# Gate scores of an eight-core vision chain from a shifted-parity map, with four shifts in place of nine

**Profile.** The page is one execution under the profiler, slowest core; times in us unless marked ns, Lnnn a source line. Parts: engine busy times, 40 slices in busy tenths (PEclk is TensorE's granted clock), DMA queues, the critical chain, the costliest instruction groups (busy, mean ns, idle before and its releaser), DMA issues.

```text
span 135.2 us, 3965 instructions; the slowest of 8 cores (134.2 to 135.2 us)
## 1 busy us (share of the span) xinstructions
PE 125.9 (93%) x1700; PEld 75.2 (56%) x1700; DVE 87.9 (65%) x215; ACT 71.1 (53%) x139; POOL 34.4 (25%) x52
## 2 busy tenths in 40 slices
PE   6989798999999999999999989999898999899980
PEld 4757786676544444444438855663386564355530
DVE  6499703267730465785857475968886964979951
ACT  4776640168765879784845072721404924786400
POOL 8867910000000000000002897000691005320000
PEclk9999999999999999999999999999999999999999
DMA  4897300008193000000000000000000000405001
GB/s 127 181 279 219 72 5 0 5 0 204 39 277 96 0 0 0 0 0 0 5 0 5 0 5 0 0 5 0 0 0 0 7 5 0 115 9 121 5 0 59
DMA packets 3841, 6.23 MB, mean 46 GB/s; under 512 B 752, under 2 KB 2608, under 8 KB 3824
## 3 DMA queue, kind: packets, MB, share of 16 engines
q1 hardware_dynamic: 3600, 5.58, 15.3%
q0 software_dynamic: 192, 0.40, 1.2%
q10 hardware_dynamic: 32, 0.01, 0.0%
HBM read 4.98 MB, written 0.20 MB: 38 GB/s over the span
## 4 chain that ended last, share of the span: by engine, by line
PE 85%; DVE 7%; ACT 3%; issue 2%; DVEq 0%
PE psum L817 26%; PE psum L1086 8%; PE psum L622 6%; PE psum L610 5%; PE psum L920 3%; PE psum L971 3%; PE psum L827 3%; PE psum L1042 3%; PE psum L752 2%; PE psum L1178 2%; PE psum L1131 2%; PE psum L953 2%; PE psum L1071 2%; PE psum L695 2%; PE psum L1094 2%; PE psum L1075 2%
## 5 line engine op out<-in xcount | busy, mean ns | idle before, releaser
L817 PE MATMUL psum<-keys_and_wv_then_pairs,w_w 128*64 128x392 f32 (+4 forms) x144 | 25.5, 506 | 0.3 <-ACT keys_and_wv_then_pairs L1786 0.2
L555 POOL TENSOR_SCALAR map_c<-keys_and_wv_then_pairs,vectors 32x392 f32<-32x392 f32 (+1 forms) x8 | 6.9, 860 | 56.7 <-DVE keys_and_wv_then_pairs L1410 56.1
L817 PEld LDWEIGHTS psum<-keys_and_wv_then_pairs,w_w 128*64 128x64 f32 x144 | 11.6, 135 | 13.9 <-issue 11.0
L622 PE MATMUL psum<-idle_zeros 128*128 128x256 bf16 x73 | 12.9, 299 | 1.0 <-DVE table_warmer L1243 1.0
L1086 PE MATMUL psum<-reached,act_tables 128*32 128x392 f16 (+2 forms) x288 | 12.8, 306 | 0.5 <-DVE reached L1552 0.4
L1086 PEld LDWEIGHTS psum<-reached,act_tables 128*32 128x32 f16 x288 | 6.5, 96 | 5.8 <-DVE reached L1552 2.3
L1399 DVE TENSOR_SCALAR keys_and_wv_then_pairs<-psum,vectors 64x392 f32<-64x392 f32 (+5 forms) x15 | 8.2, 548 | 2.3 <-PE psum L817 2.2
L817 PE MATMUL psum<-keys_and_wv_then_pairs,w_dw 128*64 128x280 f32 (+1 forms) x72 | 9.3, 397 | 0.0
L1786 ACT ACTIVATE keys_and_wv_then_pairs<-psum,vectors 64x392 f32<-64x392 f32 (+5 forms) x15 | 7.8, 517 | 2.9 <-PE psum L817 2.7
L622 PEld LDWEIGHTS psum<-idle_zeros 128*128 128x128 bf16 x73 | 6.7, 107 | 3.9 <-issue 1.8
L1419 DVE TENSOR_SCALAR keys_and_wv_then_pairs<-psum 64x392 f32<-64x392 f32 (+3 forms) x10 | 5.0, 500 | 3.4 <-PE psum L817 3.3
(11 more groups left out here) (217 smaller groups left out, 253.9 us busy)
## 6 DMA issues: line engine op xcount, KB each, us to landing
w_l<-pack_l SPq DMA_DIRECT2D x1, 768.0 KB, 4.9
w_dw<-pack_dw SPq DMA_DIRECT2D x2, 256.0 KB, 5.9
w_gate<-pack_gate SPq DMA_DIRECT2D x1, 464.0 KB, 7.9
x_parity<-xp SPq DMA_DIRECT2D x1, 392.0 KB, 4.9
near_products<-xq SPq DMA_DIRECT2D x1, 392.0 KB, 6.3
weighted<-argument SPq DMA_DIRECT2D x4, 98.0 KB, 2.9
weighted<-argument POOLq DMA_DIRECT2D x4, 98.0 KB, 2.9
w_w<-pack_w SPq DMA_DIRECT2D x2, 192.0 KB, 4.3
```

The costliest lines, as they stand in the source:

```text
L555: nc.gpsimd.tensor_scalar(inner(PC, r0, nr)[at:at + 32], src[:, first:first + nr, 1 + q:1 + q + SIDE - 1:2], V[lanes, VCOL["vb"]:VCOL["vb" ...
L622: nc.tensor.matmul(psum[:, bk, 0:IDLE], zeros[:, 0:128], zeros[:, :], start=True, stop=True)
L817: mm = nc.tensor.matmul(psum[MAIN[h], bk, 0:n * SIDE], w[:, x, h, :], maps[h][:, span(h, first, n, entries), x:x + SIDE], start=(x == 0 an ...
```

**Old kernel.**

| | before |
|---|---|
| time, median of 3 runs | 137.58 us (137.06 to 137.59) |
| time of the profiled execution | 136.98 us, span of its slowest core (core 1) 135.2 us |
| spans of the eight cores | 134.2 to 135.2 us |
| granted TensorE clock, mean of a core | 1.000 on six cores, 0.996 on core 4, 0.994 on core 7 |
| busy share of the span | TensorE 93%, VectorE 65%, ScalarE 53%, GpSimd 25% |
| chain of waits, by engine | TensorE 85%, VectorE 7%, ScalarE 3%, issue 2% |
| window read here | 10.9 to 25.1 us: end of the attention, projection, x1, gate scores |

**Task.**

```python
# x: (4, 32, 56, 56) float32
def window_attention(x, wq, wk, wv, wo, go, bo):      # MID = 16 channels, windows of 7 x 7
    Qw, Kw, Vw = to_win(conv(x, wq)), to_win(conv(x, wk)), to_win(conv(x, wv))
    attn = softmax(einsum('bci,bcj->bij', Qw, Kw) * SCALE, axis=-1)
    out = from_win(einsum('bij,bcj->bci', attn, Vw))
    return bn(conv(out, wo), go, bo, 1e-05)           # wo: 1x1, 16 -> 32 channels
x = window_attention(x, wq, wk, wv, wo, go, bo) + x   # "x1"
t = softmax(conv(x, wt, pad=1), axis=1)               # wt: 3x3, 32 -> 8 channels: the gate
x = silu(bn(conv(t, wp), gp, bp, 0.001)) + x
for dw, ga, ba, pw, gb, bb in ((dw1, g1, b1, pw1, g2, b2), (dw2, g3, b3, pw2, g4, b4)):
    x = silu(bn(conv(x, dw, pad=1, groups=CH), ga, ba, 1e-05))
    x = silu(bn(conv(x, pw), gb, bb, 1e-05))
# then: L1, three steps of two 3x3 convolutions; L2, normalisation and attention over
# 3x3 neighbours; L3, a piecewise quadratic network
```

**Patch.** The gate's scores are computed from x1 by another map. X1 (29x29, in memory that PC uses later) holds parity (p, q) shifted down by p and right by q, with a border of zeros: at (r, c) it has the pixel of row 2(r-p)+p and column 2(c-q)+q. A 3x3 convolution whose output is by parity then needs shifts by 0 or 1 in each direction only: 4 shifts for 4 quarters, 16 matmuls of the same 196 columns. The rest of the change follows from it:

- `x_parity` comes shifted from the host; as the bias is added over the whole of it, six small GpSimd memsets set its borders back to zero. The bias of `x_pairs` is now added after them.
- The projection writes rows of 29. Rows 0 to 3 of X1 and rows 1 to 3 of each later quarter (counted in the quarter) need the first half of the windows' rows only. They go to a bank of their own and are made into X1 as soon as the half y=0 is projected (`wo_early`); the other four rows of each quarter follow. This makes eight more projection matmuls of one row each, and three zero matmuls (`clear_borders`) of 377, 232 and 232 columns.
- Group 2 is scaled by GpSimd in place of VectorE; probabilities of group 1 are turned before group 0 is attended, and so on; the two `idle` matmuls before group 3 is turned are gone.

```diff
--- before.py
+++ after.py
@@ -44,13 +44,16 @@
 SLOTS = 2 * QUARTERS
 SCORE_BANKS = [4, 6, 4, 6]
 TURN_BANKS, ATTEND_BANKS, RAW_BANK = [2, 3], [0, 7], 1
-POOL_SCALED = 2
+POOL_SCALED = 3
 KVW = TOK + MID
 TALL = 64 + TOK
 KVC = GROUPS * TOK
 KV_BANKS = [0, 1, 2, 3]
 
 GATE = 8
+SHIFTED = HALF + 1
+EARLY_ROWS, LATE_ROWS = (1, 3), (4, 4)
+EARLY_BANK, LATE_BANKS = 4, [5, 6]
 GBLK = QW // 2
 STEPS = 3
 
@@ -153,7 +156,7 @@
 
 
 PACKS = {
-    "gate": {"wo": 4 * 32, "wt": 9 * 32, "wp": 4 * 128},
+    "gate": {"wo": 4 * 32, "wt": 4 * 32, "wp": 4 * 128},
     "dw1": {"dw1": 3 * 2 * 64, "pw1": 128},
     "prep": {"wq": 32, "wk": 32, "sel": 4 * 32, "d2": 16, "d3": 32, "avg": 128, "neg_avg": 128},
     "dw2": {"dw2": 3 * 2 * 64, "pw2": 128},
@@ -257,6 +260,7 @@
         PA = sb("map_a", [128, PADDED, PADDED])
         PB = sb("map_b", [128, PADDED, PADDED])
         PC = sb("map_c", [128, PADDED, PADDED])
+        X1 = PC[:, :, :].rearrange("p r c -> p (r c)")[:, 0:SHIFTED * SHIFTED].rearrange("p (r c) -> p r c", c=SHIFTED)
         UA = sb("plain_a", [128, NPIX])
         UB = sb("plain_b", [128, NPIX])
         UC = sb("plain_c", [128, NPIX])
@@ -273,7 +277,7 @@
 
         wv_x = sb("wv_and_x_windows", [128, MID + NWIN * TOK + 64 - TOK])
         wv_sb, xwin = wv_x[:, 0:MID], wv_x[:, MID:]
-        xp = sb("x_parity", [128, NPIX])
+        xp = sb("x_parity", [128, SHIFTED, SHIFTED])
         G = sb("qk_product", [128, 128])
         arena = sb("keys_and_wv_then_pairs", [128, QUARTERS * NWIN * KVW + 512])
         kvz = arena[:, 0:QUARTERS * NWIN * KVW].rearrange("p (b w c) -> p b w c", b=QUARTERS, w=NWIN)
@@ -447,7 +451,7 @@
             zero_first zero_g zero_kv zero_kv_pool zero_sx zero_maps
             g_mm g_sb kv_mm kv_act kv_dve kv_v kv_v_pool scaled xb kb_wide
             s_mm values_mm s_max s_sub s_exp s_v s_sum s_rec p_ready p_last t_mm t_ev pv_mm pv_ev
-            wo_mm x1_ready wt_mm gt_raw gt_in gt_step gt_sub gt_exp gt_tr gt_ev
+            wo_early wo_mm x1_ready wt_mm gt_raw gt_in gt_step gt_sub gt_exp gt_tr gt_ev
             wp_mm wp_act x1_pairs
             prep_mm zero_qk2 prep_sb prep_done d23_w identb
             dw1_mm dw1_act pw1_mm hid_pad x_pad dw2_mm dw2_act pw2_mm
@@ -471,7 +475,7 @@
             sp.dma_start(xwin[:, half:2 * half], d["xw"][:, MID + half:]).then_inc(S["in_xw1"], 16)
             sp.dma_start(V[:, :], d["vec"]).then_inc(S["in_vec"], 16)
             sp.dma_start(ident[:, :], d["ident"]).then_inc(S["in_ident"], 16)
-            sp.dma_start(xp[:, :], d["xp"]).then_inc(S["in_xp"], 16)
+            sp.dma_start(xp[:, :, :].rearrange("p r c -> p (r c)"), d["xp"]).then_inc(S["in_xp"], 16)
             sp.dma_start(x_pairs, d["xq"]).then_inc(S["in_xp"], 16)
             def load(*names):
 
@@ -536,9 +540,19 @@
                                         .to_broadcast([TALL, SLOTS, TOK]), ALU.mult).then_inc(S["p_ready"], 1)
 
             pool.wait_ge(S["in_xp"], 32)
-            for g, m in enumerate((xp[:, :], x_pairs)):
+            scale_probs(0)
+            nc.gpsimd.tensor_scalar(xp[:, :, :], xp[:, :, :], vcol("bo"), 1.0, ALU.add, ALU.mult).then_inc(S["xb"], 1)
+            for g in range(1, POOL_SCALED):
                 scale_probs(g)
-                nc.gpsimd.tensor_scalar(m, m, vcol("bo"), 1.0, ALU.add, ALU.mult).then_inc(S["xb"], 1)
+            pool.wait_ge(S["p_ready"], POOL_SCALED)
+            for p in range(2):
+                pool.wait_ge(S["xb"], 1 + p)
+                nc.gpsimd.memset(xp[64 * p:64 * p + 64, 0 if p else HALF, :], 0.0).then_inc(S["xb"], 1)
+            for j, (p, q) in enumerate(PAR):
+                pool.wait_ge(S["xb"], 3 + j)
+                nc.gpsimd.memset(xp[32 * j:32 * j + 32, :, 0 if q else HALF], 0.0).then_inc(S["xb"], 1)
+            pool.wait_ge(S["xb"], 7)
+            nc.gpsimd.tensor_scalar(x_pairs, x_pairs, vcol("bo"), 1.0, ALU.add, ALU.mult).then_inc(S["xb"], 1)
             pool.wait_ge(S["s_mm"], GROUPS)
             for m in X + HID:
                 nc.gpsimd.memset(m, 0.0).then_inc(S["zero_maps"], 1)
@@ -717,41 +731,65 @@
                 pe.wait_ge(S["pv_ev"], GROUPS // 2 * (y + 1))
                 if y == 0:
                     pe.wait_ge(S["s_sub"], GROUPS)
+                def project_rows(b, j, r0, n, bank, at):
+
+                    p, q = PAR[j]
+                    out = psum[32 * j:32 * j + 32, bank, SHIFTED * at:SHIFTED * (at + n)]
+                    return nc.tensor.matmul(out.rearrange("p (r c) -> p r c", c=SHIFTED)[:, :, q:q + HALF],
+                                            wo[:, b, :], px[:, r0:r0 + n, p, :, q], start=True, stop=True,
+                                            skip_group_check=True)
+
                 for b in (2 * h, 2 * h + 1):
+                    if not y:
+                        for j in (0, 1):
+                            if b == 0:
+                                project_rows(b, j, 0, 1, EARLY_BANK, 0)
+                            else:
+                                project_rows(b, j, 0, 1, LATE_BANKS[(b - 1) // 2], LATE_ROWS[1] * ((b - 1) % 2 + 1) - 1)
                     for j, (p, q) in enumerate(PAR):
-                        split = (WIN + 1 - p) // 2
-                        r0, r1 = (split, QROWS) if y else (0, split)
-                        at = QROWS * (b % 2)
-                        mm = nc.tensor.matmul(psum[32 * j:32 * j + 32, 4 + h, HALF * (at + r0):HALF * (at + r1)],
-                                              wo[:, b, :], px[:, r0:r1, p, :, q], start=True, stop=True,
-                                              skip_group_check=True)
+                        if y:
+                            mm = project_rows(b, j, LATE_ROWS[0] - p, LATE_ROWS[1] - 1 + p, LATE_BANKS[h],
+                                              LATE_ROWS[1] * (b % 2))
+                        else:
+                            mm = project_rows(b, j, EARLY_ROWS[0] - p, EARLY_ROWS[1], EARLY_BANK,
+                                              1 + EARLY_ROWS[1] * b)
                 return mm
 
-            for i in range(GROUPS + 1):
-                if i == 1:
-                    attend(0)
-                if i < GROUPS:
-                    idle(TURN_IDLE[i], 3 if i == 0 else RAW_BANK)
-                    turn_probs(i)
-                if i >= 2:
-                    if i == GROUPS:
-                        project_out(0, 0)
-                    attend(i - 1)
-            project_out(1, 0)
+            def clear_borders():
+
+                pe.wait_ge(S["s_sub"], GROUPS)
+                for bank, n in [(EARLY_BANK, 1 + EARLY_ROWS[1] * QUARTERS)] + [(bk, 2 * LATE_ROWS[1]) for bk in LATE_BANKS]:
+                    nc.tensor.matmul(psum[:, bank, 0:SHIFTED * n], zeros[:, 0:128],
+                                     zeros[:, 0:1].to_broadcast([128, SHIFTED * n]), start=True, stop=True,
+                                     skip_group_check=True)
+
+            idle(TURN_IDLE[0], 3)
+            turn_probs(0)
+            idle(TURN_IDLE[1], 3)
+            turn_probs(1)
+            attend(0)
+            idle(TURN_IDLE[2], RAW_BANK)
+            turn_probs(2)
+            attend(1)
+            clear_borders()
+            turn_probs(3)
+            attend(2)
+            project_out(0, 0)
+            attend(3)
+            project_out(1, 0).then_inc(S["wo_early"], 1)
             for h in range(2):
                 project_out(h, 1).then_inc(S["wo_mm"], 1)
 
 
-            wt = W["wt"].rearrange("p (o m) -> p o m", o=9)
+            wt = W["wt"].rearrange("p (o m) -> p o m", o=4)
             idle(4, 0)
             pe.wait_ge(S["x1_ready"], 2)
-            for o in range(9):
-                dr, dc = o // 3 - 1, o % 3 - 1
+            for o, (dr, dc) in enumerate(PAR):
                 for b in range(QUARTERS):
-                    r = 1 + dr + QROWS * b
+                    r = dr + QROWS * b
                     mm = nc.tensor.matmul(psum[32 * b:32 * b + 32, 2, 0:QW], wt[:, o, :],
-                                          PA[:, r:r + QROWS, 1 + dc:1 + dc + HALF],
-                                          start=(o == 0), stop=(o == 8), skip_group_check=True)
+                                          X1[:, r:r + QROWS, dc:dc + HALF],
+                                          start=(o == 0), stop=(o == 3), skip_group_check=True)
             mm.then_inc(S["wt_mm"], 1)
 
             idle(3, 0)
@@ -1291,14 +1329,30 @@
                                                 .to_broadcast([TALL, SLOTS, TOK]), ALU.mult).then_inc(S["p_last"], 1)
 
 
-            dve.wait_ge(S["xb"], 1)
+            dve.wait_ge(S["xb"], 7)
             dve.wait_ge(S["scaled"], 6)
-            dve.wait_ge(S["zero_maps"], 1)
-            for h in range(2):
+            def quarter_rows(m, first, n, b0, nb):
+
+                whole = m[:, 1:, :].rearrange("p (b r) c -> p b (r c)", r=QROWS)
+                return whole[:, b0:b0 + nb, SHIFTED * (first - 1):SHIFTED * (first - 1 + n)]
+
```

(40 more changed lines are left out.)

**Outcome.** The kernel now needs 1.5% less time.

| | before | after |
|---|---|---|
| time, median | 137.4 us (137.06 to 137.59, 4 runs) | 135.43 us (135.27 to 135.49, 4 runs) |
| ratio after to before | | 0.9853, 95% interval 0.9829 to 0.9877 |
| spans of the cores in the profiled execution | 134.2 to 135.2 us | 132.2 to 133.6 us |
| granted TensorE clock, mean of a core | 0.994 to 1.000 | 0.990 to 1.000 |
| projections end, to gate matmuls start, to their end (median core) | 20.92, 21.88, 25.07 us | 20.80, 21.51, 23.04 us |

The account below looks back on a forecast made before the run. The prediction took TensorE with one VectorE step to bound the time where the change acts, every step waiting for the one before. Gate 1.77 plus x1 0.3, attention 0, gave 2.1 us less: 135.5 us, between 134.8 and 136.4.

Parts of the forecast that it names:

- The gate's term: Gate matmuls on TensorE: 16 of the same width in place of 36 leave 1.42 of 3.19 us, so 1.77 us go.
- The term of x1: VectorE making x1 before the gate: fewer columns come late; 0.3 us off, as the second late part waits for the last projection.
- The attention's term: Attention before the projection: savings and added costs together counted as 0 us.
- The border clearing: Zero matmuls on TensorE in the attention: 841 columns against the idle pair's 512, an estimated cost of 0.4 to 0.5 us.
- The eight short projection matmuls: Eight more short matmuls on TensorE, counted in the attention's sum: an estimated cost of 0.2 to 0.3 us.
- the idle pair: Two idle matmuls before group 3 is turned: taking them out gives 0.32 us back.
- a hidden wait: Attention: turning probabilities one group ahead hides waits of ScalarE's copies; no size given.
- GpSimd's scaling of group 2: Attention: takes 0.85 us after the reciprocal ends at 14.43; probabilities ready at about 15.35 us, 0.15 us after the earlier turn.
- the memsets: GpSimd's six memsets of the borders: should end near 16.5 us, long before x1 at 20.
- The way to slower: TensorE's granted clock halves for some 5 us: work 2.5 us more, attention's detour 1 us, giving 138.9 us; chance of slower 0.03.

**Why the prediction was right, and where its terms were off.**

**The outcome.** The change was forecast to save 2.1 us and to give 135.5 us; it gave 135.43 us, 2.0 us less than before. The main cause is the gate's convolution with 16 matmuls in place of 36: its stretch fell from 3.19 to 1.53 us, 1.66 of the 2.05 us that the trace shows. With twenty such matmuls put back into the changed kernel the stretch was 3.20 us again, and the first depthwise convolution started 1.66 us later, counted from the first turn of probabilities. Nothing behind it took up any of this: from the gate's end to that convolution it is 7.45 us before and 7.44 after.

**The gate's term** was put at 1.77 us, the old duration times 20/36; it measured 1.66. The step that is off is the pure proportion. (3.19 - 1.53) / 20 is 0.083 us for a matmul, and 16 of them are 1.33 us; 0.20 us remain, which did not shrink with the number. This split rests on two counts only, 16 and 36; with 36 the nine shifts of the old map (3.19 us) and the four of the new one (3.20 us) agree.

**The term of x1** (VectorE makes x1 for the gate) was put at 0.3 us, and the reason given for it was partly wrong. The prediction shrank VectorE's 1.17 us with the share of columns that come late, and had the second late piece wait for the last projection. It also took 20.54 us for the end of the last projections. That is the end of the first half's late part, which released VectorE; the last one ended at 20.92 us, with VectorE already at work, so the wait was not there in the kernel before either. In the changed kernel VectorE works through all four pieces, 1.48 us without a gap, and the start of the first piece sets the end. That start moved from 20.66 to 20.00 us. With the early pieces held back until the first late half was projected, VectorE started at 20.55 and the gate at 22.08 us, both 0.57 us later when counted from the first turn: the whole delay arrived. What the four pieces add to VectorE (0.31 us, not in the sum at all) took half of it back. Measured from the end of the last projection the step shrank by 0.25 us, close to the 0.3; that it is close is luck, because two errors cancelled.

**The attention's term** was put at zero and measured 0.13 us in favour. It is the sum of larger terms, each misjudged, so its nearness to zero is in part luck:

- The border clearing, estimated at 0.4 to 0.5 us, costs 0.32 us on the path: by that the projection starts later in the changed kernel than in the kernel before with the new order and no clearing. Run twice, it moved all behind it by another 0.36 us.
- The eight short projection matmuls, estimated at 0.2 to 0.3 us, cost next to nothing: from the first projection to the end of the last it is 2.67 us before (18.24 to 20.91) and 2.70 after (18.10 to 20.80). The rows that they project were part of longer matmuls before, so the columns are the same. This estimate was too high by almost all of it, the worst-sized term of the prediction.
- The new order on the kernel before (one group turned ahead, group 2 scaled by GpSimd, the idle pair gone) starts the gate 0.47 us earlier, if GpSimd's bias of `x_pairs` is moved so that it doesn't hold up VectorE, and 0.29 us earlier if it isn't. The prediction gave the idle pair 0.32 us and named the rest, a hidden wait, without a size. No run takes the pair out by itself, so this split isn't shown. In the changed kernel, where the pair is out, putting the old order back started the gate 0.30 us later.

The parts fit together: 0.47 less 0.32 and 0.03 is 0.12 us, against the 0.13 seen.

GpSimd's scaling of group 2 was forecast to end at 15.35 us and ended at 15.38, and the memsets near 16.5 and ended at 16.54 us. But the prediction held 15.35 us to be 0.15 us later than group 2 had been turned before, at 15.21 us, and that is a misreading. In the order of the old kernel the turn at 15.21 us is that of group 1; group 2 comes behind the next three `idle` matmuls, as its chain of waits (start us, us, what) shows:

```profile
15.60 0.33 PE psum L622 x3
15.93 0.39 PE psum L678 x4
```

In the changed kernel group 2 is turned at 15.43 us, 0.50 us earlier than before. So GpSimd's scaling did not make group 2 late; it ended 0.05 us before a turn that the new order had moved forward.

**The way to slower**, a fall of TensorE's clock, did not come: the cores' mean granted clock was 0.990 to 1.000 after, against 0.994 to 1.000 before, and from 12 to 31 us, where the change acts, it was 1.00 on every core after. The terms given for this case, 135.5, 2.5 and 1 us, add up to 139.0 and not to 138.9 us, and no row stands behind the 1 us.

**What stays open.** The changed kernel with the old order of turning took 0.76 us longer by the ratio of its times, of which the trace shows 0.30 us up to the first depthwise convolution. The runs with matmuls back and with the late start of x1 moved somewhat less in time than in the trace (1.35 against 1.66 us, 0.33 against 0.57). The time is that of the slowest core, and behind the first depthwise convolution's start the cores of one profiled execution differ by more than these effects: 101.9 to 103.3 us in the changed kernel, 102.3 to 103.5 us with the old order back. So times place single parts only to a few tenths of a microsecond. The trace does better: counted from the first turn, the gate starts within 0.11 us on all cores of an execution, and the stretch from the gate's end to the depthwise convolution is 7.44 to 7.45 us in every kernel.

**What to carry to other kernels.**

For a small stretch on the path, split the price of one more matmul from the fixed part before scaling the whole with the count: a run with the old count put back gives both. Where a step of VectorE is cut in pieces so that some can start early, count when the first piece starts and what the pieces cost together, and ask whether the last input or the work itself ends last. When VectorE and GpSimd are both given work near the path, look at which of their instructions run at the same time, not only at what each waits for.

**What the runs showed of the hardware.**

A GpSimd instruction held up one of VectorE until it had ended. VectorE's product of two tensors in SBUF (113x392, float32), which scales group 3, takes 0.57 us in the kernel before. In that kernel with the new order of turning, with GpSimd's bias of `x_pairs` running from 15.35 to 16.27 us the product began at 15.47 and ended at 16.68, 0.41 us after it. In the changed kernel with the old order of turning it was so again, with a shorter overlap (timeline of core 5: start us, us, engine, line, what):

```profile
15.43 0.91 POOL L555 TENSOR_SCALAR near_products<-near_products,vectors 128x784 f32<-128x784 f32 x1
...
16.04 0.71 DVE L1328 TENSOR_TENSOR scores<-scores,score_rows 113x392 f32<-113x392 f32 x1
```

Here GpSimd ends at 16.34 and VectorE at 16.75 us, once more 0.41 us later, as if the product had done no more than start until then. Beside GpSimd's memsets, which write and don't read, the same product took 0.57 us: in the kernel before, in the changed kernel, and in the kernel with the new order once the bias was moved behind them. No run has it with GpSimd idle. The Trainium skill states this in the page SBUF — State Buffer, section "SBUF: two separate sides": VectorE and GpSimd share a pair of ports as an exclusive lock, which for a VectorE instruction with two SBUF inputs matters only against a GpSimd instruction that reads SBUF, and the later one is blocked until the first ends. The cases here agree: 1.21 and 0.71 us beside the bias, 0.57 us beside memsets.
